# Graph message passing with a sorted scatter: relative destinations spread by DMA, two constant operands moved into PSUM

## The chip, the cores and the metric

One Trainium2 chip; the kernel runs on one core. The metric is device time in microseconds of that core, median of several runs. The profile is one further execution, taken by the hardware profiler.

## The reference, cut to what matters

200,000 edges of 64 attributes each, 12,500 nodes of 64 features, `src` and `dst` given per edge, the edges sorted by `dst`. The output is summed over `src` (called `dest` in the code of the reference), the features are gathered by `dst`.

```python
hidden_edge_emb = jnp.tanh(edge_emb @ W1 + b1) @ W2 + b2
msg = hidden_atom_emb[edge_list[:, 1]] * hidden_edge_emb
attn = jnp.exp(msg @ linear_coef)
dest = edge_list[:, 0]
num = jax.ops.segment_sum(msg * attn, dest, num_segments=n)
den = jax.ops.segment_sum(jnp.broadcast_to(attn, msg.shape), dest, num_segments=n)
return jnp.where(den > 0, num / den, num)
...
x = _layernorm(x + _L0_gnn_ref(...), axis=-1)
```

## The kernel before, in words

The edges are taken in 391 steps of 512 (128 partitions of J = 4). In each step the kernel makes 512 rows of 66 numbers (the message times its weight, the weight, and the low seven bits of `src`) and scatters them into a DRAM table that is sorted by blocks of 128 nodes (98 blocks). Later each block's rows are read back and summed by a matmul with a 0/1 matrix. The edges are cut into four parts (`BODIES`), each with its own table: while the steps of part c + 1 run, the blocks of part c are summed in between; the last part's blocks are summed in a tail, together with the division, the residual and the layer norm.

What each engine does in step s, in its order:

- SyncE loads `ed` (the edges' attributes, 128 KB, L414) and `win` (a window of 128 nodes' features, L416), each a ring of 4, and in every second step `rel_row` (the relative destinations of two steps, one partition, 2 KB, L423). It also reads the blocks back (`back_all`, L449; in the tail `back1`, L470) and clears tables.
- TensorE keeps running ranks of the rows in psRank (L573 to L590), transposes `ed` (L598), spreads 512 relative destinations to all partitions by a matmul of ones with `rel_row` into psRel (L602), makes h2 of the step before (L609, L611), gathers the features of the step before by a one-hot matmul (L619, psX), and makes h1 (L625). Between these, `middle()` puts the block sums in (L632; tail L656).
- VectorE finds the slots of the rows by a maximum over psRank (L923), compares psRel with the partition's number to get `onehot` (L926), multiplies psH2 by the gathered features (L931, called rows here), splits the next windows into bf16 pieces (L899, L904), makes `hot` by comparing the block numbers with an iota (L890), multiplies the rows by the coefficients (L942, `weighted`) and sums them (L945). For a block it adds the sum of an earlier one (L960) and makes the 0/1 matrix by comparing `iota_n` with the low bits that were read back (L952, called a pick here). The slots of step s wait until the rows that were scattered eight steps earlier from the same buffer have landed (L922).
- ScalarE copies out of PSUM, computes tanh and exp, and scales the rows (L757).
- GpSimd issues the scatter of step s - 2 as four indirect DMAs of 128 rows (L509), once ScalarE has made the rows. In the tail it does three elementwise operations for each group of seven blocks (L521 to L525).

The engines run through the same list of steps and are tied by semaphores alone; each works its instructions in order. All eight PSUM banks are in use: psT, psH1, psH2, psRel, psX and psRank are banks 0 to 5, and banks 6 and 7 take the block sums. In the tail, banks 0 to 3 take sums too (psTail).

Of the kernel before, what the change touches and what calls it, by code (L numbers as in the profile page):

```python
# [5 lines left out]
ALU = mybir.AluOpType  # L6
ACT = mybir.ActivationFunctionType
AX = mybir.AxisListType
F32 = mybir.dt.float32
BF16 = mybir.dt.bfloat16  # L10
# [3 lines left out]
P = 128  # L14
D = 64
J = 4
# [13 lines left out]
def node_sums_kernel(nc, x, src, dst, edge, W1, b1, W2, b2, coef, out):  # L30
# [39 lines left out]
    with ExitStack() as ctx:  # L70
        def sb(name, shape, dt=F32):
            return ctx.enter_context(nc.sbuf_tensor(name, shape, dt))

        def sem(name):
            return ctx.enter_context(nc.semaphore(name))
# [68 lines left out]
        win_low = sb("win_low", [P, RING, D], BF16)  # L144
        win_high = win[:, :, :].bitcast(BF16).rearrange("p u (f h) -> p u f h", h=2)[:, :, :, 1]
        win_middle = rest[:, :, :].bitcast(BF16).rearrange("p u (f h) -> p u f h", h=2)[:, :, :, 1]
        rel_row = sb("rel_row", [1, 2, 2 * GE], BF16)
        hot = sb("hot", [P, 2, J, NBK], BF16)
        slot = sb("slot", [P, UNROLL, J], U32)
        onehot = sb("onehot", [P, 2, GE], BF16)  # L150
# [35 lines left out]

        psT, psH1, psH2, psRel, psX, psRank = bank[:6]
        psSums = [bank[6], bank[7]]
        psTail = [[bank[0], bank[1]], [bank[2], bank[3]]]


        iotas = sem("iotas")
# [31 lines left out]
        h1_made = sem("h1_made")  # L224
        h1_ready = sem("h1_ready")
        h2_made = sem("h2_made")
        rel_spread = sem("rel_spread")
        onehot_ready = sem("onehot_ready")
        x_made = sem("x_made")
        x_ready = sem("x_ready")  # L230
# [152 lines left out]
        def _(sp):  # L383
# [17 lines left out]
            def step(s, u, i, middle):  # L401
                if not real(s):
                    return
                middle()
                last = isinstance(s, int) and s == NG - 1
                np_ = PL if last else P
                r = u % RING
                if r == 0:

                    n = min(RING, NG - s) if isinstance(s, int) else RING  # L410
                    step.bases = nc.values_load_multi_w_load_instructions(
                        base_row[0:1, bass.ds(s, n)], engines=[mybir.EngineType.SP], min_val=0, max_val=LAST_WINDOW)[1]
                late(sp, edT_made, s - RING + 1)
                sp.dma_start(ed[0:np_, r, :], edge[bass.ds(s * GE, np_ * J), :].rearrange("(p j) f -> p (j f)", j=J)).then_inc(ed_in[r], 16)  # L414
                late(sp, x_made, s - RING + 1)
                sp.dma_start(win[:, r, :], x[bass.ds(step.bases[r], P), :]).then_inc(win_in[r], 16)  # L416
                if isinstance(s, int) and s == 1:
                    sp.wait_ge(rel_out, 16)
                if u % 2 == 1 or last:


                    e0, n = (s, 1) if last else (s - 1, 2)
                    sp.dma_start(rel_row[0:1, r // 2, 0:n * GE],  # L423
                                 rel_dram[bass.ds(e0, n), :].rearrange("g e -> (g e)").rearrange("(a e) -> a e", a=1)).then_inc(rel_in[r // 2], 16)

            sp.wait_ge(iotas, 4 + PARTS)

# [123 lines left out]
        def _(pe):  # L551
            pe.wait_ge(src_float, 1)
            pe.wait_ge(consts, 1)
            for t in range(GT):
                n = min(P, T // J - t * P)
                for j in range(J):
                    m = pe.transpose(bank[t][:, j * P:j * P + n], src4f[0:n, t, j::J], ident[0:n, 0:n])
                m.then_inc(src_turned, 1)
            pe.wait_ge(src_back, GT)
            pe.wait_ge(matrices_in, 16 * 4)  # L560
# [4 lines left out]
            def step(s, u, i, middle):  # L565
# [19 lines left out]
                if have:  # L585
                    pe.wait_ge(hot_ready, s + 1)
                    o = hot[:, h, :, :]
                    m = pe.matmul(psRank[:, 0:J * NBK], count_own[:, :], o, start=False, stop=False, skip_group_check=True)  # L588
                    for j in range(J - 1):
                        m = pe.matmul(rank4[:, j + 1:J, :], ones_b[:, :], o[:, j:j + 1, :].to_broadcast([P, J - 1 - j, NBK]),  # L590
                                      start=False, stop=False, skip_group_check=True)
                    m.then_inc(rank_made, 1)
                    r = u % RING
                    use = i * (UNROLL // RING) + u // RING + 1
                    pe.wait_ge(ed_in[r], use * 16)

                    for a in range(2):
                        m = pe.transpose(psT[:, a * P:a * P + P], ed[:, r, a * P:a * P + P], ident[:, :])  # L598
                    m.then_inc(edT_made, 1)
                    pe.wait_ge(rel_in[r // 2], use * 16)  # L600
                    late(pe, onehot_ready, s)
                    pe.matmul(psRel[:, :], ones_b[0:1, :], rel_row[0:1, r // 2, h * GE:h * GE + GE],  # L602
                              start=True, stop=True).then_inc(rel_spread, 1)
                middle()
                if have_prev:
                    pe.wait_ge(h1_ready, s)
# [64 lines left out]
            run_steps(pe, step, block, drain)  # L671
            pe.wait_ge(windows_checked, 1)
            pe.wait_ge(x_ready, NG)
            pe.matmul(psX[:, 0:2], ones_f[:, :], viol[:, :], start=True, stop=True).then_inc(viol_made, 1)
            pe.wait_ge(sum_kept, TAIL)
            pe.wait_ge(part_counted, PARTS)
            pe.wait_ge(rows_ready, NG)
# [26 lines left out]
        def _(act):  # L704
# [14 lines left out]
            for t in range(GT):  # L719
                n = min(P, T // J - t * P)  # L720
                act.wait_ge(src_turned, t + 1)
                nc.scalar.copy(srcT[:, t * P * J:t * P * J + n * J].rearrange("p (g j) -> p j g", j=J),
                               bank[t][:, :].rearrange("p (j g) -> p j g", j=J)[:, :, 0:n]).then_inc(src_back, 1)
            for b in range(28, NB, 14):
                clear_first(act, b, 14)
            act.wait_ge(consts, 2)
# [101 lines left out]
        def _(dve):  # L828
# [27 lines left out]
            nc.vector.tensor_scalar(drop_own[:, :], ident[:, :], -BIG, None, ALU.mult).then_inc(consts, 1)  # L856

            dve.wait_ge(weights_in, 16 * 4)
            link(nc.vector.tensor_copy(b2h[:, :], b2f[:, :]))
            link(nc.vector.tensor_scalar(b2s[:, :], b2h[:, :], ident[0:3, 0:1], None, ALU.mult))  # L860
            for k in (1, 2):
# [20 lines left out]

            split_src(0)
            dve.wait_ge(low_ready, 1)
            coef_j = coef_b[:, :].rearrange("p (a f) -> p a f", a=1).to_broadcast([P, J, D])
            iota_j = iota_b[:, 0:NBK].rearrange("p (a b) -> p a b", a=1).to_broadcast([P, J, NBK])

            def make_hot(s, u):
# [17 lines left out]
            def step(s, u, i, middle):  # L906
# [13 lines left out]
                if real(s):  # L920
                    dve.wait_ge(rank_made, s + 1)
                    late(dve, scattered[u], i * (16 * J))  # L922
                    nc.vector.tensor_reduce(slot[:, u, :], psRank[:, 0:J * NBK].rearrange("p (j b) -> p j b", j=J), AX.X, ALU.max).then_inc(slot_ready, 1)  # L923
                    dve.wait_ge(rel_spread, s + 1)
                    late(dve, x_made, s - 1)
                    nc.vector.tensor_scalar(onehot[:, h, :], psRel[:, :], part[:, 0:1], None, ALU.is_equal).then_inc(onehot_ready, 1)  # L926
                middle()
                if real(s - 1):
                    dve.wait_ge(h2_made, s)
# [19 lines left out]
            def picks(to, low):  # L949

                shape = [P, to.shape[1], P]
                return nc.vector.tensor_tensor(to, iota_n[:, :].rearrange("p (a n) -> p a n", a=1).to_broadcast(shape),  # L952
                                               low.to_broadcast(shape), ALU.is_equal)

            def keep(g, b, u):
# [86 lines left out]
            dve.wait_ge(part_counted, PARTS)  # L1042
            nc.vector.tensor_reduce(limits[0:1, 0:PARTS], counts[0:1, :, :], AX.X, ALU.max)
            dve.wait_ge(viol_made, 1)
            nc.vector.tensor_reduce(limits[0:1, 2 * PARTS:2 * PARTS + 1], psX[0:1, 0:2], AX.X, ALU.max)
            link(nc.vector.tensor_reduce(limits[0:1, PARTS:2 * PARTS], counts[0:1, :, 0:NB - 1], AX.X, ALU.min))
            for c in range(PARTS):
                nc.vector.tensor_scalar(limits[0:1, c:c + 1], limits[0:1, c:c + 1], float(CAP[c] * P), None, ALU.is_gt)
# [75 lines left out]
```

## Time and profile before

| what | value |
|---|---|
| median of 3 runs | 2319.56 us (2296.25 to 2322.49) |
| profiled execution | 2301.51 us; its span 2298.3 us, mean granted TensorE clock 0.895 |
| busy: PE, weight loads, VectorE, ScalarE, GpSimd | 85%, 64%, 68%, 43%, 73% of the span |
| DMA queues of SP, of GpSimd | 147.96 MB and 52.95 MB; 25.5% and 7.2% of the DMA engines' span |

Busy time is the time in which an engine had an instruction in work; register, semaphore and DMA-issuing instructions of the other queues don't count. GpSimd's indirect DMAs do count: they last while GpSimd makes their descriptors, not until the rows land. Times are from the span's start.

### The profile page before, as it was taken

What the parts mean: (1) busy time and instruction counts of PE and PEld (TensorE: products, weight loads), DVE (VectorE), ACT (ScalarE), POOL (GpSimd) and SP (SyncE); (2) the same over time, 40 slices, a digit from 0 to 9 for tenths busy, and PEclk for the clock granted to TensorE, in tenths of its full rate; (3) what the DMA queues carried; (4) which work ended last, traced back from release to release, by engine and by line L of the source; (5) the groups of instructions that cost most, each with busy time, mean ns of one, the idle gap of its engine ahead of it and who ended that gap; (6) DMA issues with size and microseconds to landing.
All of it is one profiled execution on the core that took longest, in us unless ns stands there. A gap on an engine that the chain in (4) does not pass through costs nothing.

```text
span 2298.3 us, 56401 instructions
## 1 busy us (share of the span) xinstructions
PE 1963.9 (85%) x15969; PEld 1461.7 (64%) x15969; DVE 1573.7 (68%) x3590; ACT 985.8 (43%) x3870; POOL 1681.9 (73%) x1620
## 2 busy tenths in 40 slices
PE   2888778878799999999989998989988999888485
PEld 1555545545577777777756776766766887676474
DVE  4865555555677777767666876776857787776496
ACT  2644444443444444434443544443434444344055
POOL 1777777777777777777777777777777777777443
PEclk9988898897889888889888988998979999999798
DMA  5222222223433333333333333343423333332253
GB/s 145 67 72 71 65 72 65 65 72 87 127 97 96 92 101 93 95 97 102 82 92 86 102 102 88 99 104 88 106 68 102 99 104 106 96 94 61 82 136 82
DMA packets 273484, 210.20 MB, mean 91 GB/s; under 512 B 121373, under 2 KB 247409, under 8 KB 273408
## 3 DMA queue, kind: packets, MB, share of 16 engines
q1 hardware_dynamic: 203535, 147.96, 25.5%
q0 software_dynamic: 50048, 52.95, 7.2%
q10 hardware_dynamic: 19825, 8.39, 1.6%
q8 instruction: 34, 0.56, 0.1%
q14 instruction: 42, 0.34, 0.1%
HBM read 132.24 MB, written 76.88 MB: 91 GB/s over the span
## 4 chain that ended last, share of the span: by engine, by line
POOL 62%; issue 23%; PE 7%; DVE 4%; DMA 2%; ACT 1%; POOLq 1%; DVEq 0%; ACTq 0%; SPq 0%
POOL scattered_rows L509 62%; DVE index_f L952 2%; DMA scattered_rows<-rows,slot 2%; PE bank L656 1%; PE bank L611 1%; PE bank L625 1%; PE bank L632 1%; PE bank L619 1%; ACT rows L757 1%; PE bank L602 1%; PE bank L590 0%; PE bank L588 0%; PE bank L598 0%; POOLq L506 0%; PE bank L576 0%
## 5 line engine op out<-in xcount | busy, mean ns | idle before, releaser
L509 POOL DMA_INDIRECT scattered_rows<-rows,slot x1564 | 1619.2, 1035 | 526.2 <-issue 472.6
L923 DVE TENSOR_REDUCE slot<-bank 128x4 uint32<-128x396 f32 x391 | 222.4, 569 | 491.4 <-DMA scattered_rows<-rows,slot 432.6
L632 PEld LDWEIGHTS bank<-back_all,index_f 128*128 128x128 f32 x2940 | 405.6, 208 | 50.9 <-issue 31.8
L632 PE MATMUL bank<-back_all,index_f 128*128 128x65 f32 x2940 | 398.5, 287 | 17.2 <-DVE acc L960 17.2
L757 ACT ACTIVATE rows<-rows 128x64 f32<-128x64 f32 x1564 | 411.6, 337 | 0.1
L737 ACT COPY edT<-bank 128x256 f32<-128x256 f32 x391 | 145.4, 372 | 609.0 <-PE bank L598 606.0
L741 ACT COPY xg<-bank 128x256 f32<-128x256 f32 x391 | 145.6, 372 | 555.2 <-PE bank L619 546.4
L611 PEld LDWEIGHTS bank<-W2d,h 128*128 128x128 f32 x1564 | 230.7, 212 | 132.3 <-issue 127.2
L611 PE MATMUL bank<-W2d,h 128*128 128x128 f32 x1564 | 312.3, 328 | 0.0
L625 PE MATMUL bank<-edT,W1d 128*128 128x256 f32 x782 | 301.0, 470 | 0.5 <-ACT edT L737 0.5
L926 DVE TENSOR_SCALAR onehot<-bank,part 128x512 bf16<-128x512 f32 x391 | 290.6, 743 | 9.0 <-PE bank L602 8.9
L588 PE MATMUL bank<-hot,count_own 128*128 128x396 bf16 x391 | 142.5, 364 | 131.4 <-DVE hot L890 130.2
L931 DVE TENSOR_TENSOR rows<-bank,xg 128x256 f32<-128x256 f32 x391 | 164.0, 419 | 127.8 <-ACT xg L741 126.8
L952 DVE TENSOR_TENSOR index_f<-iota_n,back_all 128x640 f32<-128x640 f32 x294 | 240.5, 818 | 0.0
L890 DVE TENSOR_TENSOR hot<-iota_b,block_b 128x396 bf16<-128x396 bf16 x391 | 221.1, 566 | 0.0
L619 PE MATMUL bank<-win,onehot 128*128 128x64 bf16 x1564 | 210.3, 205 | 0.0
L619 PE MATMUL bank<-rest,onehot 128*128 128x64 bf16 x1564 | 210.2, 206 | 0.0
L619 PE MATMUL bank<-win_low,onehot 128*128 128x64 bf16 x1564 | 209.6, 205 | 0.0
L573 PE MATMUL bank<-hot,drop_own 128*128 128x396 bf16 x391 | 141.9, 363 | 76.5 <-DVE slot L923 76.2
L753 ACT ACTIVATE h<-bank,b1c 128x256 f32<-128x256 f32 x391 | 184.8, 473 | 31.7 <-PE bank L625 31.6
L590 PE MATMUL bank<-hot,ones_b 128*128 128x297 bf16 (+2 forms) x1173 | 182.0, 267 | 0.0
L576 PE MATMUL bank<-hot,ones_b 128*128 128x99 bf16 (+2 forms) x1173 | 180.4, 266 | 0.0
(114 smaller groups left out, 2945.3 us busy)
## 6 DMA issues: line engine op xcount, KB each, us to landing
ed<-in_edge_attr SPq DMA_DIRECT2D x390, 128.0 KB
back_all<-scattered_rows SPq DMA_DIRECT2D x294, 165.0 KB, 2.4
scattered_rows<-rows,slot POOLq DMA_INDIRECT x1564
scattered_rows<-zero SPq DMA_DIRECT2D x33, 396.0 KB
index_i<-scattered_rows SPq DMA_DIRECT2D x98, 132.0 KB, 2.1
win<-in_x SPq DMA_DIRECT2D x391, 32.0 KB
scattered_rows<-zero ACTq DMA_DIRECT2D x5, 693.0 KB, 13.7
rel_row<-relative_dst SPq DMA_DIRECT2D x195, 2.0 KB
```

The source lines that it names most:

```text
L509: nc.gpsimd.indirect_dma_start(out=rows_dram[:, :], out_offset=bass.IndirectOffsetOnAxis(ap=slot[:, v, j:j + 1], axis=0), in_=rows[:, v, j ...
L590: m = pe.matmul(rank4[:, j + 1:J, :], ones_b[:, :], o[:, j:j + 1, :].to_broadcast([P, J - 1 - j, NBK]), start=False, stop=False, skip_grou ...
L611: m = pe.matmul(o[:, a * P:a * P + P], h1[:, h1_, a * P:a * P + P], W2d[:, :], start=False, stop=(a == 1))
L619: m = pe.matmul(psX[:, j * D:j * D + D], onehot[:, h1_, j:GE:J], pieces[k], start=(k == 0), stop=(k == 2))
L625: pe.matmul(psH1[:, 0:2 * P], W1d[:, :], edT[:, h, :], start=True, stop=True).then_inc(h1_made, 1)
L632: m = pe.matmul(psSums[u % 2][:, 0:ACC], pick0[:, u % PR, k, :], back0[:, u, k, 0:ACC], start=(k == 0), stop=(k == CAP[c] - 1))
L753: nc.scalar.activation(h1[:, h, :], psH1[:, 0:2 * P], ACT.Tanh, bias=b1c[:, 0:1]).then_inc(h1_ready, 1)
L757: m = nc.scalar.mul(rows[:, v, j, 0:D], rows[:, v, j, 0:D], rows[:, v, j, ATT:ATT + 1])
L890: nc.vector.tensor_tensor(hot[:, u % 2, :, :], iota_j, block_b[:, bass.ds(s * J, J)].rearrange("p (j a) -> p j a", a=1).to_broadcast([P, J ...
L923: nc.vector.tensor_reduce(slot[:, u, :], psRank[:, 0:J * NBK].rearrange("p (j b) -> p j b", j=J), AX.X, ALU.max).then_inc(slot_ready, 1)
L926: nc.vector.tensor_scalar(onehot[:, h, :], psRel[:, :], part[:, 0:1], None, ALU.is_equal).then_inc(onehot_ready, 1)
L952: return nc.vector.tensor_tensor(to, iota_n[:, :].rearrange("p (a n) -> p a n", a=1).to_broadcast(shape), low.to_broadcast(shape), ALU.is_ ...
```

## The change

- The relative destinations of two steps are read by the same DMA queue into all 128 partitions (`rel_all`, each partition the same 1,024 bf16 numbers) instead of into one. VectorE's comparison (L926) reads them there, in bf16 from SBUF, and waits for the DMA itself (`rel_in`). The matmul that spread them, its bank psRel and the semaphore `rel_spread` go.
- Bank 3, which this frees, holds from the start a copy of `iota_n` and one of the coefficients (`iota_p`, `coef_p`). The picks (L952) and `weighted` (L942) read these instead of the copies in SBUF; their other operand stays in SBUF.
- What else used bank 3 moves: psTail takes bank 4 in its place, the transposes of `src` at the start too, and the sum of violations at the end goes through psRank instead of psX.

```diff
-        rel_row = sb("rel_row", [1, 2, 2 * GE], BF16)
+        rel_all = sb("rel_all", [P, 2, 2 * GE], BF16)
...
-        psTail = [[bank[0], bank[1]], [bank[2], bank[3]]]
+        psTail = [[bank[0], bank[1]], [bank[2], bank[4]]]
+        iota_p, coef_p = bank[3][:, 0:P], bank[3][:, P:P + D]
...
-                    sp.dma_start(rel_row[0:1, r // 2, 0:n * GE],
-                                 rel_dram[bass.ds(e0, n), :].rearrange("g e -> (g e)").rearrange("(a e) -> a e", a=1)).then_inc(rel_in[r // 2], 16)
+                    sp.dma_start(rel_all[:, r // 2, 0:n * GE],
+                                 rel_dram[bass.ds(e0, n), :].rearrange("g e -> (g e)").rearrange("(a e) -> a e", a=1).to_broadcast([P, n * GE])).then_inc(rel_in[r // 2], 16)
...
-                    m = pe.transpose(bank[t][:, j * P:j * P + n], src4f[0:n, t, j::J], ident[0:n, 0:n])
+                    m = pe.transpose(bank[t + t // 3][:, j * P:j * P + n], src4f[0:n, t, j::J], ident[0:n, 0:n])
...
-                    pe.wait_ge(rel_in[r // 2], use * 16)
-                    late(pe, onehot_ready, s)
-                    pe.matmul(psRel[:, :], ones_b[0:1, :], rel_row[0:1, r // 2, h * GE:h * GE + GE],
-                              start=True, stop=True).then_inc(rel_spread, 1)
...
-            pe.matmul(psX[:, 0:2], ones_f[:, :], viol[:, :], start=True, stop=True).then_inc(viol_made, 1)
+            pe.wait_ge(part_counted, PARTS)
+            pe.matmul(psRank[:, 0:2], ones_f[:, :], viol[:, :], start=True, stop=True).then_inc(viol_made, 1)
...
+            nc.vector.tensor_copy(coef_p, coef_b[:, :])
...
-            coef_j = coef_b[:, :].rearrange("p (a f) -> p a f", a=1).to_broadcast([P, J, D])
+            link(nc.vector.tensor_copy(iota_p, iota_n[:, :]))
+            coef_j = coef_p.rearrange("p (a f) -> p a f", a=1).to_broadcast([P, J, D])
...
-                    dve.wait_ge(rel_spread, s + 1)
+                    dve.wait_ge(rel_in[u % RING // 2], (i * (UNROLL // RING) + u // RING + 1) * 16)
                     late(dve, x_made, s - 1)
-                    nc.vector.tensor_scalar(onehot[:, h, :], psRel[:, :], part[:, 0:1], None, ALU.is_equal).then_inc(onehot_ready, 1)
+                    nc.vector.tensor_scalar(onehot[:, h, :], rel_all[:, u % RING // 2, h * GE:h * GE + GE], part[:, 0:1], None, ALU.is_equal).then_inc(onehot_ready, 1)
...
-                return nc.vector.tensor_tensor(to, iota_n[:, :].rearrange("p (a n) -> p a n", a=1).to_broadcast(shape),
+                return nc.vector.tensor_tensor(to, iota_p.rearrange("p (a n) -> p a n", a=1).to_broadcast(shape),
                                                low.to_broadcast(shape), ALU.is_equal)
```

## Rows read from the trace of the kernel before

**Rows 1.** The chain that ended last: shares of the span by engine.

```profile
POOL 62%; issue 23%; PE 7%; DVE 4%; DMA 2%; ACT 1%; POOLq 1%; DVEq 0%; ACTq 0%; SPq 0%
```

**Rows 2.** Line L509: duration in ns (min/median/max), first and last start in us.

```profile
L509 POOL DMA_INDIRECT scattered_rows<-rows,slot x1564: 963/967/1595, 58.2 to 2153.1; - x196
```

**Rows 3.** Timeline of GpSimd, 704 to 714: start, us, what, [idle before <-releaser].

```profile
705.79 1.54 POOL L509 DMA_INDIRECT scattered_rows<-rows,slot  x1 [0.30 <-issue]
...
712.80 1.30 POOL L509 DMA_INDIRECT scattered_rows<-rows,slot  x1 [0.30 <-issue]
```

**Rows 4.** Stages: length, busy (instructions) of PE, PEld, DVE, ACT, POOL; clock; DMA share.

```profile
60.00:590.00 530.00, 430.66 (x3288) 272.72 (x3288) 321.94 (x747) 249.17 (x958) 405.73 (x408) 0.87 0.27 72
590.00:1800.00 1210.00, 1105.79 (x8999) 843.74 (x8998) 859.65 (x1985) 518.71 (x2015) 936.06 (x899) 0.88 0.36 95
1800.00:2154.00 354.00, 303.21 (x2687) 240.47 (x2684) 252.14 (x596) 136.79 (x535) 275.94 (x257) 0.95 0.32 89
```

**Rows 5.** Timeline of VectorE, 704 to 714.

```profile
705.68 0.82 DVE L952 TENSOR_TENSOR index_f<-iota_n,back_all 128x640 f32<-128x640 f32 x1
...
712.69 0.56 DVE L890 TENSOR_TENSOR hot<-iota_b,block_b 128x396 bf16<-128x396 bf16 x1
```

**Rows 6.** Timeline of all engines, 404 to 420.

```profile
408.75 0.42 DVE L931 TENSOR_TENSOR rows<-bank,xg 128x256 f32<-128x256 f32 x1 [0.25 <-ACT xg L741]
408.79 0.97 POOL L509 DMA_INDIRECT scattered_rows<-rows,slot  x1 [0.30 <-issue]
408.92 0.28 SPq L423 DMA_DIRECT2D rel_row<-relative_dst  x1
...
418.04 0.74 DVE L926 TENSOR_SCALAR onehot<-bank,part 128x512 bf16<-128x512 f32 x1
```

**Rows 7.** Groups by line: count | busy us, mean ns of one | idle before.

```profile
L926 DVE TENSOR_SCALAR onehot<-bank,part 128x512 bf16<-128x512 f32 x391 | 290.6, 743 | 9.0 <-PE bank L602 8.9
L952 DVE TENSOR_TENSOR index_f<-iota_n,back_all 128x640 f32<-128x640 f32 x294 | 240.5, 818 | 0.0
L890 DVE TENSOR_TENSOR hot<-iota_b,block_b 128x396 bf16<-128x396 bf16 x391 | 221.1, 566 | 0.0
L942 DVE TENSOR_TENSOR weighted<-rows,coef_b 128x256 f32<-128x256 f32 x391 | 163.4, 418 | 0.1
L899 DVE TENSOR_TENSOR rest<-win 128x128 f32<-128x128 f32 x196 | 55.3, 282 | 14.8 <-DMA win<-in_x 14.6 <-issue 0.2
```

**Rows 8.** Timeline of all engines, 57.9 to 64.

```profile
58.00 0.42 DVE L878 TENSOR_SCALAR hiT<-srcT 128x512 int32<-128x512 int32 x1
58.20 1.24 POOL L509 DMA_INDIRECT scattered_rows<-rows,slot  x1 [49.66 <-ACT rows L757]
...
59.13 0.53 DVE L881 CAST low_f<-loT 128x512 f32<-128x512 int32 x1
...
62.29 0.97 POOL L509 DMA_INDIRECT scattered_rows<-rows,slot  x1 [0.30 <-issue]
...
62.73 0.17 DVE L878 TENSOR_SCALAR hiT<-srcT 128x32 int32<-128x32 int32 x1
...
63.11 0.17 DVE L881 CAST low_f<-loT 128x32 f32<-128x32 int32 x1
```

**Rows 9.** DMA issues: count, KB each, median us to landing.

```profile
back_all<-scattered_rows SPq DMA_DIRECT2D x294, 165.0 KB, 2.4
```

**Rows 10.** Timeline of VectorE, 2150 to 2235 (the tail).

```profile
2157.66 4.30 DVE L952 TENSOR_TENSOR index_f<-iota_n,index_i 128x512 f32<-128x512 f32 x7 [29.04 <-DMA index_i<-scattered_rows]
...
2200.91 2.85 DVE L952 TENSOR_TENSOR index_f<-iota_n,index_i 128x512 f32<-128x512 f32 x2
...
2204.43 3.24 DVE L952 TENSOR_TENSOR index_f<-iota_n,index_i 128x512 f32<-128x512 f32 x4
...
2230.71 3.24 DVE L952 TENSOR_TENSOR index_f<-iota_n,index_i 128x512 f32<-128x512 f32 x4
```

**Rows 11.** The chain that ended last, 2100 to 2299.

```profile
2169.09 6.12 PE bank L656 x56
```

More of the change, by code:

```diff
@@ L226, in node_sums_kernel @@
         h2_made = sem("h2_made")
-        rel_spread = sem("rel_spread")
         onehot_ready = sem("onehot_ready")
@@ L722, in _ @@
                 nc.scalar.copy(srcT[:, t * P * J:t * P * J + n * J].rearrange("p (g j) -> p j g", j=J),
-                               bank[t][:, :].rearrange("p (j g) -> p j g", j=J)[:, :, 0:n]).then_inc(src_back, 1)
+                               bank[t + t // 3][:, :].rearrange("p (j g) -> p j g", j=J)[:, :, 0:n]).then_inc(src_back, 1)
             for b in range(28, NB, 14):
@@ L1044, in _ @@
             dve.wait_ge(viol_made, 1)
-            nc.vector.tensor_reduce(limits[0:1, 2 * PARTS:2 * PARTS + 1], psX[0:1, 0:2], AX.X, ALU.max)
+            nc.vector.tensor_reduce(limits[0:1, 2 * PARTS:2 * PARTS + 1], psRank[0:1, 0:2], AX.X, ALU.max)
             link(nc.vector.tensor_reduce(limits[0:1, PARTS:2 * PARTS], counts[0:1, :, 0:NB - 1], AX.X, ALU.min))
```

## The prediction

> **What bounds the kernel now.** I read the chain of work that ended last first: GpSimd is 62% of it and issue time another 23%, so the kernel lasts as long as GpSimd needs to issue its indirect DMAs [rows 1]. The list of that one line then says how long one takes: 1564 of them, 963 ns at least, 967 ns in the median, 1595 ns at most [rows 2]. Most therefore run at a floor of 0.967 us, with 0.30 us of issue before each (the bracket behind every GpSimd row [rows 3]); four of them make a step, so no step is shorter than 4 x 1.27 = 5.08 us. What can be won is what stands above the floor.
>
> The busy time by stage shows where that is [rows 4]. Before 590 us, where no blocks are summed: 405.73 - 408 x 0.967 = 11.2 us above the floor, 27 ns a DMA. From 590 to 1800, one block a step: 936.06 - 899 x 0.967 = 66.7 us. From 1800 to 2154, up to one and a half blocks a step: 275.94 - 257 x 0.967 = 27.4 us. Together 105 us.
>
> The timelines say what causes it. An indirect DMA that began at 705.79 took 1.54 us [rows 3]; VectorE had begun a pick (iota_n against back_all, both in SBUF) at 705.68 and ended it at 706.50 [rows 5]. The DMA ended at 707.33, 0.83 us after the pick, as if it had started over there. The same holds at 712.80 (1.30 us) with the hot comparison of two SBUF operands, begun at 712.69 and over at 713.25. But at 408.79 a DMA took its plain 0.97 us although the product of L931 had begun at 408.75: that one reads psH2 from PSUM and only xg from SBUF [rows 6]. So an indirect DMA waits where it begins inside a VectorE instruction with two SBUF inputs, and not otherwise. VectorE and PE are not the bound: in the middle stage VectorE has 859.65 us of work in 1210, and PE, the busiest of the others, 1105.79 [rows 4].
>
> **The change, part by part.** *Picks and coefficients read PSUM.* Each becomes an instruction of L931's kind and stops delaying GpSimd. Price of the picks: in the two later stages 94.1 us stand above the floor; the other VectorE work would make 1156 x 27.5 ns = 31.8 us of it, as in the first stage, which leaves 62.3 us to the picks. The remaining 43.0 us I share by count times length squared (an instruction's chance to be met and the rest of it that is then waited for both grow with its length): weighted 391 x 0.418^2 = 68, hot 391 x 0.566^2 = 125, the window splits 196 x 0.282^2 twice, 31 [rows 7]. Weighted's part is 68/225 of it, 13.1 us. Released: 75 us, all of it on the path, since GpSimd is never without work in these stages.
>
> The operations themselves should not get slower: 256 elements with a PSUM operand took 0.42 us [rows 6], with none 0.418 [rows 7]. The Trainium skill (VectorE: DVE Perf Modes, "The TRN2 errata") gives a fixed 58 cycles to an SBUF source and 120 to a PSUM source, an estimated 65 ns more for each moved read, of which only the tail's 98 picks would count, 6 us. The trace does not agree, and the sum has nothing for it.
>
> *The one-hot compares bf16 from SBUF.* Now it is 0.743 us for 512 elements out of PSUM [rows 7]. VectorE's pace at one source from SBUF is seen in L878: 0.42 us for 512 elements, 0.17 for 32 [rows 8], 0.52 ns an element against 1.04 for L952 and L942 ((0.818 - 0.418)/384). At 1.04 the 512 elements are 0.53 of the 0.743; at 0.52 the whole would be 0.48 us. I take 0.48, between 0.743 if the pace does not change and something shorter for two 16-bit sides, which no row shows. That saves VectorE 0.26 us a step and buys nothing directly.
>
> But this pace may have its own collision. The only such operations beside indirect DMAs are four of L878 to L881 from 58.00 to 59.66: the DMA that began at 58.20 took 1.24 us, 0.27 too long, and the last of the four took 0.53 instead of 0.42; four short ones from 62.73 to 63.28 lay inside the DMA of 62.29, which took its 0.97 [rows 8]. So they collide when a DMA begins (or at some later instant), not throughout. If one instant of each DMA counts and phases are even, the one-hots cost 391 x 0.48^2/2/1.339 = 34 us (1.339 us is 2094/1564, the mean distance of two DMAs). Bounds: 0, if every one-hot starts just behind the begin of a DMA and ends before the next, and 34; if the whole length counted, 188 (a rival). I take 20.
>
> *Phases.* VectorE's order after the one-hot moves forward 0.26 us where it need not wait for xg. The hot comparison keeps two SBUF inputs. It now accounts for 125/225 x 43 = 24 us; at even phases it would be 391 x 0.566^2/2/1.339 = 47. It can lose up to 23, or gain as much. I take a loss of 6.
>
> *PE's spread matmul and its two waits go.* PE loses one matmul a step; it is not the bound, so nothing, and it gets the room that a shorter step needs: 91% busy at 5.4 us a step would otherwise be 96% at 5.1.
>
> *The DMA spreads to 128 partitions.* 196 transfers of 256 KB instead of 2 KB, 50 MB more, by the same queue, SP's, behind win and ahead of the next ed. Landing hides: the relative destinations issued at 408.92 were used at 418.04 [rows 6], 9.1 us later, and a block of 165 KB lands in 2.4 us [rows 9]. VectorE's one-hot now waits for that landing itself; queued behind it are L931, hot and weighted, and PE's x matmuls wait for it. DMA engines were 36% busy in the middle stage [rows 4]. Cost 0; without that cover it would be up to 2.4 us every second step, 1.2 a step, which VectorE's idle time (350 us over the 225 steps of the middle stage, 1.56 a step) would still take.
>
> *Startup, the violation sum through psRank, banks 3 and 4 exchanged:* two short copies before the first step against one matmul less in it; the new wait on part_counted is over long before the last scatter. 0, give or take 1 us.
>
> *The tail.* After 2186 VectorE sets the pace: from 2204.43 to 2230.71 are three groups of seven blocks, 8.76 us each [rows 10]. Four picks took 3.24 us there and two took 2.85, beside GpSimd's arithmetic, where seven undisturbed ones took 4.30, 0.614 each. Undisturbed, a group would save (3.24 - 2.46) + (2.85 - 1.23) = 2.4 us, to 6.4. PE is next: 56 rows, seven blocks, in 6.12 us [rows 11]; with seven transposes beside I estimate 6.8 us a group, and 7.7 if the granted clock fell to the 0.88 of the middle stage [rows 4]. Over some 10 groups 6.8 us saves 20 and 7.7 saves 11; I take 13, and 0 to 20 as bounds.
>
> **Sum.** -75 + 20 + 6 - 13 = -62 us. Against the profiled execution's own 2301.5 us (span 2298.3, 3.2 around it): 2240 us. That execution lies in the lower half of the runs shown (2296 to 2322, median 2319.56).
>
> **The rivals.** *The gain is handed back.* Hot at even phases (+23) and the one-hots at 34, with PE's clock holding the tail: -75 + 23 + 34 = -18, 2283 us. For it: VectorE's phase hangs on GpSimd's through the landings, so a shift can put hot just where a DMA begins. Against: hot costs half its even-phase price now, and where L931 waits for xg, as at 408.75 [rows 6], the wait takes the shift up.
>
> *The one-hot keeps its 0.74 us,* with one SBUF source and no collision: the change does not do the half it names, and the phases stay. -75 - 13: 2213 us. No row shows a bf16 comparison at a faster pace.
>
> *Slower: the fast comparison keeps GpSimd from its descriptors for its whole length,* not at an instant. Place: every one-hot, 391 of them; price 0.48 each, 188 us: -75 + 188 + 6 - 13 = +106, 2407 us. It turns the change into a loss from 0.21 us of stall a one-hot ((75 - 6 + 13)/391). The DMA of 58.20 speaks for a fifth of that (0.27 us against 1.2 us of such work), the one of 62.29 for none.
>
> *The stall is not caused by the two SBUF inputs.* Then nothing is released: 2301.5 + 20, 2320 us. The Trainium skill (SBUF — State Buffer, "Who interferes with whom") says, as an inference, that such an instruction takes only the shared read interface while descriptor generation needs the write interface, so that it should not stall these DMAs, and that the two-port modes do; by that rule this change gives away for nothing. The DMAs of 705.79 and 712.80 say otherwise.
>
> **How the numbers follow.** The forecast gets 0.55, the gain handed back 0.20, the unchanged one-hot 0.12, slower 0.07, nothing released 0.04, the rest unknown. 2% is about what a measurement of this kernel can tell from no change. The range goes from the unchanged one-hot with the full 20 us in the tail (2206, half a per cent off for scatter) to the handed-back gain with as much on top: 2195 to 2300. Faster by over 2%: nearly all of the forecast and the unchanged one-hot, 0.67; within: the handed-back gain, nothing released and the forecast's edge, 0.26; slower 0.07.
>
> **What would show it.** In the profile after, the indirect DMA's mean should fall from 1034 ns (1617.73/1564) to about 1000, with its median still 967; the picks and weighted should last as before and overlap plain 0.97 us DMAs; the one-hot 0.3 to 0.5 us; no wait of VectorE for the spread; a tail group near 7 us. Wrong it would be if the median itself rises (a stall in every DMA), if long DMAs now begin inside one-hots or hots as often as they did inside picks, or if GpSimd waits for ScalarE's rows.

## The result, and the profile after

| | before | after |
|---|---|---|
| median time, us | 2321.02 (2296.25 to 2326.68, 4 runs) | 2200.25 (2197.11 to 2203.06, 4 runs) |
| ratio | | 0.9494, 95% interval 0.9434 to 0.9555 |
| profiled execution: time, span, us | 2301.5, 2298.3 | 2198.89, 2195.8 |
| begin of the last indirect DMA, us | 2153.05 | 2067.4 |
| from there to the end of the span, us | 145.2 | 128.4 |

The kernel became faster by 5%. The prediction said 2240 us with a range of 2195 to 2300; the time lies in it, near its lower edge. Between the two profiled executions the gain is 102.6 us, 85.6 in the steps and 16.9 in the tail; everything below accounts for these 102.6. The medians lie 120.8 us apart, because the profiled execution of the kernel before was one of its shorter ones; no trace shows what its longer ones spent.

The chain of waits of the kernel after, by engine, is the answer to [rows 1]. GpSimd still bounds it:

```profile
POOL 61%; issue 23%; PE 7%; DVE 3%; ACT 2%; DMA 2%; POOLq 1%; DVEq 0%; ACTq 0%; SPq 0%
```

Its one costly line, as in [rows 2]: duration in ns (min/median/max), first and last start in us.

```profile
L509 POOL DMA_INDIRECT scattered_rows<-rows,slot x1564: 963/971/1389, 58.4 to 2067.4; - x196
```

The longest DMA fell from 1595 to 1389 ns, the mean from 1035 to 981. By stage, with the columns of [rows 4]:

```profile
60.00:590.00 530.00, 406.13 (x3211) 271.88 (x3211) 282.80 (x757) 251.50 (x966) 404.32 (x413) 0.88 0.37 100
590.00:1800.00 1210.00, 1072.96 (x9334) 859.03 (x9332) 817.18 (x2102) 545.61 (x2123) 923.02 (x943) 0.92 0.47 126
1800.00:2154.00 354.00, 297.29 (x2748) 259.31 (x2746) 247.24 (x614) 149.46 (x623) 232.13 (x236) 0.94 0.46 122
```

Above 967 ns a DMA stand now 404.32 - 413 x 0.967 = 4.9 us in the first stage (11.2 before) and 923.02 - 943 x 0.967 = 11.1 in the second (66.7 before). The last window now holds the end of the steps and the tail together.

The timeline of VectorE and GpSimd, 711.8 to 716.3, shows the mechanism in one step (answering [rows 3, 5]; each engine's other rows in between are left out):

```profile
711.85 0.41 DVE L941 TENSOR_TENSOR weighted<-rows,bank 128x256 f32<-128x256 f32 x1
...
712.06 0.97 POOL L509 DMA_INDIRECT scattered_rows<-rows,slot  x1 [0.30 <-issue]
...
712.76 0.82 DVE L951 TENSOR_TENSOR index_f<-bank,back_all 128x640 f32<-128x640 f32 x1
...
713.33 0.97 POOL L509 DMA_INDIRECT scattered_rows<-rows,slot  x1 [0.30 <-issue]
...
715.73 0.56 DVE L889 TENSOR_TENSOR hot<-iota_b,block_b 128x396 bf16<-128x396 bf16 x1
...
715.88 1.25 POOL L509 DMA_INDIRECT scattered_rows<-rows,slot  x1 [0.30 <-issue]
```

A DMA that begins inside the weighted product or inside a pick now takes its plain 0.97 us. One that begins inside hot, which still has two SBUF inputs, takes 1.25 and ends at 717.13, 0.84 us after hot's end at 716.29.

I booked, for each of the 1564 DMAs, what it took above 967 ns to the VectorE instruction in flight at its begin (us, and the number of DMAs; the last row is everything within 8 ns of the floor):

| in flight at the begin | before | after |
|---|---|---|
| pick | 60.5 (198) | 0.0 (1) |
| weighted | 13.7 (97) | 0.0 (1) |
| hot | 27.6 (99) | 13.9 (80) |
| window splits (rest, win_low) | 5.3 (62) | 1.5 (16) |
| one-hot | 0.0 | 2.5 (49) |
| none of these | 0.3 | 0.5 |
| under 8 ns each | -0.6 | 3.0 |
| sum | 106.9 | 21.4 |

The sum fell by 85.5 us, which is the 85.6 of the steps. This table is the measure used for the experiments below.

The DMAs did not move out of the way of picks and weighted. Counting every DMA that began inside one, delayed or not, there are 213 in picks and 135 in weighted before, 237 and 160 after. Hot too was met as often, 125 times before and 129 after; but before it had 0.41 us left in the mean when the DMA began, and after only 0.23.

VectorE's groups after, as in [rows 7]:

```profile
L951 DVE TENSOR_TENSOR index_f<-bank,back_all 128x640 f32<-128x640 f32 x294 | 240.2, 817 | 0.5 <-issue 0.3
...
L889 DVE TENSOR_TENSOR hot<-iota_b,block_b 128x396 bf16<-128x396 bf16 x391 | 219.5, 561 | 0.0
...
L941 DVE TENSOR_TENSOR weighted<-rows,bank 128x256 f32<-128x256 f32 x391 | 161.1, 412 | 0.1
...
L925 DVE TENSOR_SCALAR onehot<-rel_all,part 128x512 bf16<-128x512 bf16 x391 | 143.0, 366 | 0.0
...
L951 DVE TENSOR_TENSOR index_f<-bank,index_i 128x512 f32<-128x512 f32 x98 | 62.5, 681 | 36.5 <-DMA index_i<-scattered_rows 36.4
```

The one-hot is half as long as before. It waits for nothing (0.0 before it), so the spread DMA is always there in time. Two one-hots with the DMAs beside them, from the timeline of the kernel after around 1002 and 1014:

```profile
1002.01 0.34 DVE L925 TENSOR_SCALAR onehot<-rel_all,part 128x512 bf16<-128x512 bf16 x1
...
1002.19 1.00 POOL L509 DMA_INDIRECT scattered_rows<-rows,slot  x1 [0.30 <-issue]
...
1013.69 0.97 POOL L509 DMA_INDIRECT scattered_rows<-rows,slot  x1 [0.30 <-issue]
...
1014.19 0.56 DVE L925 TENSOR_SCALAR onehot<-rel_all,part 128x512 bf16<-128x512 bf16 x1
```

The one-hot in flight at the first DMA's begin costs that DMA 0.03 us. The other, which begins half a microsecond behind a DMA's begin, is itself stretched, to 0.56 us, and the DMA keeps its 0.97: there VectorE pays, and VectorE has time.

The DMA issues, as in [rows 9] (last column: median us from issue to landing, where the profile has it):

```profile
rel_all<-relative_dst SPq DMA_DIRECT2D x195, 256.0 KB
back_all<-scattered_rows SPq DMA_DIRECT2D x294, 165.0 KB, 3.4
```

A block (`back_all`), which goes by the same queue, lands 1.0 us later than before, and the picks still don't wait (0.5 us in 294). The tail, from VectorE's timeline 2100 to 2150, as in [rows 10]:

```profile
2108.23 2.48 DVE L951 TENSOR_TENSOR index_f<-bank,index_i 128x512 f32<-128x512 f32 x4
...
2115.23 2.55 DVE L951 TENSOR_TENSOR index_f<-bank,index_i 128x512 f32<-128x512 f32 x4
...
2143.41 2.53 DVE L951 TENSOR_TENSOR index_f<-bank,index_i 128x512 f32<-128x512 f32 x4
```

From 2108.23 to 2143.41 are five groups of 7.04 us (8.76 before).

### The profile page after: what moved, and what is told of

It is laid out like the page before. It is cut to its first block, busy times and chain, and to the rows that moved or that the text cites. A ratio compares the mean times of both kernels' runs of the same rounds, so it can differ in the third digit from the quotient of the medians.

```text
span 2195.8 us, 55271 instructions
## 1 busy us (share of the span) xinstructions
PE 1814.5 (83%) x15578; PEld 1420.4 (65%) x15578; DVE 1393.7 (63%) x3592; ACT 985.4 (45%) x3870; POOL 1583.9 (72%) x1620
## 4 chain that ended last, share of the span: by engine, by line
POOL 61%; issue 23%; PE 7%; DVE 3%; ACT 2%; DMA 2%; POOLq 1%; DVEq 0%; ACTq 0%; SPq 0%
POOL scattered_rows L509 60%; DMA scattered_rows<-rows,slot 2%; PE bank L652 2%; PE bank L607 1%; PE bank L628 1%; DVE index_f L951 1%; PE bank L615 1%; PE bank L621 1%; ACT rows L754 1%; ACT sq L779 1%; PE bank L590 0%; PE bank L588 0%; PE bank L598 0%; DVE hot L889 0%; PE bank L605 0%
## 5 line engine op out<-in xcount | busy, mean ns | idle before, releaser
L509 POOL DMA_INDIRECT scattered_rows<-rows,slot x1564 | 1533.8, 981 | 526.1 <-issue 469.8
L628 PEld LDWEIGHTS bank<-back_all,index_f 128*128 128x128 f32 x2940 | 385.6, 199 | 50.8 <-issue 36.6
L628 PE MATMUL bank<-back_all,index_f 128*128 128x65 f32 x2940 | 377.4, 277 | 25.1 <-DVE acc L959 25.0
L621 PE MATMUL bank<-edT,W1d 128*128 128x256 f32 x782 | 289.9, 455 | 1.5 <-ACT edT L734 1.5
L951 DVE TENSOR_TENSOR index_f<-bank,back_all 128x640 f32<-128x640 f32 x294 | 240.2, 817 | 0.5 <-issue 0.3
L573 PEld LDWEIGHTS bank<-hot,drop_own 128*128 128x128 bf16 x391 | 50.3, 129 | 213.6 <-DVE slot L922 209.8
L576 PE MATMUL bank<-hot,ones_b 128*128 128x99 bf16 (+2 forms) x1173 | 176.0, 261 | 0.0
## 6 DMA issues: line engine op xcount, KB each, us to landing
scattered_rows<-zero ACTq DMA_DIRECT2D x5, 693.0 KB, 13.1
```

The source lines that it names most:

```text
L509: nc.gpsimd.indirect_dma_start(out=rows_dram[:, :], out_offset=bass.IndirectOffsetOnAxis(ap=slot[:, v, j:j + 1], axis=0), in_=rows[:, v, j ...
L573: pe.matmul(psRank[:, 0:J * NBK], drop_own[:, :], o, start=False, stop=False, skip_group_check=True)
L621: pe.matmul(psH1[:, 0:2 * P], W1d[:, :], edT[:, h, :], start=True, stop=True).then_inc(h1_made, 1)
L628: m = pe.matmul(psSums[u % 2][:, 0:ACC], pick0[:, u % PR, k, :], back0[:, u, k, 0:ACC], start=(k == 0), stop=(k == CAP[c] - 1))
L951: return nc.vector.tensor_tensor(to, iota_p.rearrange("p (a n) -> p a n", a=1).to_broadcast(shape), low.to_broadcast(shape), ALU.is_equal)
```

## The experiments

Theory A: an indirect DMA that begins inside a VectorE instruction with two SBUF inputs is held until that instruction ends; moving one input to PSUM removes that stall, and nothing else in the change matters much. The rivals: the stall has another cause, or it is the shorter one-hot, through VectorE's time or its place, that pays.

The changed kernel's time is the one of the table above; the kernel before, taken again with each of the two sets of experiments, had medians of 2309.16 and 2319.17 us. So where two medians differ by a few us only, the stalls in the traces are the better evidence.

**Half a alone: relative destinations by DMA, picks and weighted on SBUF.** The edit to the changed kernel:

```
-            coef_j = coef_p.rearrange("p (a f) -> p a f", a=1).to_broadcast([P, J, D])
+            coef_j = coef_b[:, :].rearrange("p (a f) -> p a f", a=1).to_broadcast([P, J, D])
...
-                return nc.vector.tensor_tensor(to, iota_p.rearrange("p (a n) -> p a n", a=1).to_broadcast(shape),
+                return nc.vector.tensor_tensor(to, iota_n[:, :].rearrange("p (a n) -> p a n", a=1).to_broadcast(shape),
```

> The changed kernel with the picks (L951) and the weighted product (L941) back on their SBUF operands; the spread by DMA and the fast one-hot stay. Theory A (an indirect DMA that begins inside a VectorE instruction with two SBUF inputs waits for its end, and that is all the gain): the 75 us in the steps and the 17 us in the tail come back, mean of an indirect DMA near 1030 ns, 2280 to 2305 us. Theory B (the gain comes from the shorter one-hot and PE's missing matmul): the time stays, 2200 to 2220 us.

Measured: 2282.86 us (2277.9 to 2287.13), ratio 0.9872 [0.9835, 0.9909]. The DMA's group:

```profile
L509 POOL DMA_INDIRECT scattered_rows<-rows,slot x1564 | 1602.0, 1024 | 527.5 <-issue 470.1 <-ACT rows L754 57.4
```

Stalls: picks 47.8, weighted 19.1, hot 19.2, one-hot 1.9, 89.6 in all; the last DMA begins at 2137.0 and the tail is the old one (147 us). So the faster one-hot and the spread DMA give 17 of the 85 us in the steps (106.9 - 89.6), and the steps are shorter by just these stalls: 17.3 us from the first to the last DMA. The picks, whose code is that of the kernel before, lost 12.7 us of stalls and weighted gained 5.4, so what two unchanged instructions cost depends on where the DMAs meet them. Two rows of its timeline show such a stall:

```profile
711.49 0.42 DVE L941 TENSOR_TENSOR weighted<-rows,coef_b 128x256 f32<-128x256 f32 x1
...
711.72 1.03 POOL L509 DMA_INDIRECT scattered_rows<-rows,slot  x1 [0.30 <-issue]
```

The DMA ends at 712.75, 0.84 us after the product's end.

**Half b alone: constants in PSUM, relative destinations by PE.** PE's spread keeps its bank, so the constants take one of the two banks of the block sums:

```
-        psSums = [bank[6], bank[7]]
+        psSums = [bank[6], bank[6]]
+        psTurn = [bank[6], bank[5]]
+        iota_p, coef_p = bank[7][:, 0:P], bank[7][:, P:P + D]
...
-                late(pe, sum_kept, g - 1)
+                late(pe, sum_kept, g)
```

> The kernel before with the iota and the coefficients read from PSUM, and nothing else of the change: psRel, its matmul and the 0.74 us one-hot stay. The bank for the constants is bank 7; the block sums then have one bank instead of two in the steps, so the sum of a block waits for the one before to be kept. Theory A: 75 us in the steps and 17 in the tail, hot's 24 us remain: mean of an indirect DMA 985 to 995 ns, 2200 to 2220 us. Theory B: 2280 to 2310 us.

Measured: 3301.41 us (3291.68 to 3317.69), ratio 1.4296 [1.4224, 1.4368]. Missed by far. The waits of this kernel (total us, times, longest), and the group of its DMAs:

```profile
POOL scattered_rows L511 <- ACT rows L759: 1219.1, 259, 50.8
...
PE bank L634 <- DVE acc L964: 497.7, 291, 2.4
```

```profile
L511 POOL DMA_INDIRECT scattered_rows<-rows,slot x1564 | 1527.8, 977 | 1637.0 <-ACT rows L759 1219.1 <-issue 417.9
```

With one bank for the sums, PE waits for VectorE's keep in 291 of the 294 blocks, everything behind it on PE's queue waits too, PE becomes the bound (59% of the chain) and GpSimd starves. TensorE's granted clock, 0.87 up to 590 us as in the kernel before, was 0.64 from there to 2600, where PE waits for the keeps (0.88 from 590 to 1800 before): more of that time at the lower of its two levels, 1.2 and 2.4 GHz. So the total holds both the waits and a slower PE, and the trial is confounded for the total. What it does say: the picks' stalls are gone here too (mean 977 ns, though GpSimd now begins its DMAs elsewhere), and in its first stage, where no block is summed, hot's stalls are 10.3 us in 408 DMAs, against 6.9 in that stage before: they did not fall with the constants' move. And it shows why the bank that PE's spread gives back matters: without it the constants took one that the sums need.

**Weighted alone back on SBUF.** Only the first line of the first edit.

> The changed kernel with only the weighted product (L941) back on its SBUF coefficients. Theory A with weighted's share of 13 us: 2208 to 2216 us. If the picks alone made the stall: 2200 us, as the changed kernel.

Measured: 2213.61 us (2210.59 to 2215.22), ratio 0.9582 [0.9547, 0.9617]; 13.4 us above the changed kernel. Its groups:

```profile
L509 POOL DMA_INDIRECT scattered_rows<-rows,slot x1564 | 1546.0, 989 | 527.0 <-issue 471.3 <-ACT rows L754 55.7
...
L941 DVE TENSOR_TENSOR weighted<-rows,coef_b 128x256 f32<-128x256 f32 x391 | 164.1, 420 | 0.1
```

Weighted's stalls are back, 15.4 us in 94 DMAs, hot's nearly as before (14.9), and the time follows. One operand of one instruction is worth 13 us.

**Hot's iota from PSUM too.** This goes further than the change:

```
-            iota_j = iota_b[:, 0:NBK].rearrange("p (a b) -> p a b", a=1).to_broadcast([P, J, NBK])
+            iota_j = iota_p[:, 0:NBK].rearrange("p (a b) -> p a b", a=1).to_broadcast([P, J, NBK])
```

> The changed kernel with hot (L889) reading the PSUM copy of the iota too, in fp32, so that one of its two inputs is no longer in SBUF. Theory A: hot's stalls go, 14 us by the DMAs of the changed kernel that begin inside a hot, mean of an indirect DMA near 972 ns, 2184 to 2190 us. If the stalls only move to another instruction: 2200 us. If a mixed fp32 and bf16 comparison is slower on VectorE: nothing more, since VectorE has room.

Measured: 2181.17 us (2180.96 to 2181.36), ratio 0.9439 [0.9406, 0.9472], 19 us below the changed kernel and a little below what was expected.

```profile
L509 POOL DMA_INDIRECT scattered_rows<-rows,slot x1564 | 1515.2, 969 | 527.6 <-issue 460.2 <-ACT rows L754 67.4
...
L889 DVE TENSOR_TENSOR hot<-bank,block_b 128x396 bf16<-128x396 f32 x391 | 219.2, 561 | 0.0
```

Hot lasts the same 561 ns with one fp32 side from PSUM as with two bf16 sides from SBUF, and its stalls go from 13.9 to 0.0 us. In all 2.8 us stand above the floor, 18.6 fewer than in the changed kernel; besides hot's 13.9 these are 3.8 in the row "under 8 ns each" (-0.8 instead of 3.0) and 0.9 of the one-hot. This version beats both kernels; in its steps nearly all that is left is 1564 times 1.27 us of GpSimd.

**The tail's picks alone back on SBUF.**

```
-            def picks(to, low):
+            def picks(to, low, iota=None):
...
-                return nc.vector.tensor_tensor(to, iota_p.rearrange("p (a n) -> p a n", a=1).to_broadcast(shape),
+                return nc.vector.tensor_tensor(to, (iota_p if iota is None else iota).rearrange("p (a n) -> p a n", a=1).to_broadcast(shape),
...
-                    picks(pick1[:, k, :, :], back1[:, k, :, LOW:LOW + 1]).then_inc(pick_ready, 1)
+                    picks(pick1[:, k, :, :], back1[:, k, :, LOW:LOW + 1], iota_n[:, :]).then_inc(pick_ready, 1)
```

> The changed kernel with the picks of the tail alone back on the SBUF iota. Theory A (the 17 us that the tail lost come from its picks, which waited for GpSimd's arithmetic when both of their inputs lay in SBUF): the stretch after the last indirect DMA goes from 127 us back to about 144, the indirect DMAs keep their mean of 0.98 us, and the time is 2214 to 2220 us. Rival (the tail got shorter because of where VectorE and PE stand when it begins, or by the clock): the stretch stays within 3 us of 127 and the time at 2200.

Measured: 2223.45 us (2221.12 to 2228.03), ratio 0.958 [0.9551, 0.9609], 3 us above the expected range. VectorE's timeline in its tail:

```profile
2109.33 3.24 DVE L951 TENSOR_TENSOR index_f<-iota_n,index_i 128x512 f32<-128x512 f32 x4
...
2114.99 2.85 DVE L951 TENSOR_TENSOR index_f<-iota_n,index_i 128x512 f32<-128x512 f32 x2
...
2153.71 3.24 DVE L951 TENSOR_TENSOR index_f<-iota_n,index_i 128x512 f32<-128x512 f32 x4
```

The picks last 3.24 and 2.85 us again as in [rows 10], a group 8.88 us, and the tail is 148.3 us instead of 128.4. A like stall shows there with compute instructions of GpSimd, and in both directions: VectorE's picks and GpSimd's operations are both stretched. The group of GpSimd's first operation, here and then in the changed kernel:

```profile
L521 POOL TENSOR_TENSOR y<-acc,den 128x448 f32<-128x448 f32 x14 | 17.4, 1244 | 61.6 <-DVE den L1018 58.6 <-DMA out<-y 2.9
```

```profile
L521 POOL TENSOR_TENSOR y<-acc,den 128x448 f32<-128x448 f32 x14 | 13.1, 937 | 57.5 <-DVE den L1018 52.9 <-DMA out<-y 4.6
```

The other 3 us or so are in the steps, where hot's stalls came out at 18.1 instead of 13.9 with the same code.

**VectorE's order given back its length.** A copy that nobody uses stands behind each one-hot:

```
+        pad_x = sb("pad_x", [P, 5, D])
...
+                    nc.vector.tensor_copy(pad_x[:, :, :], coef_p.rearrange("p (a f) -> p a f", a=1).to_broadcast([P, 5, D]))
```

> The changed kernel with one more VectorE instruction behind each one-hot, a copy of 320 elements that reads PSUM and is used by nobody; it gives VectorE's order its old length back (about 0.4 us) without a second SBUF input. Theory A (the hot comparison's stalls fell from 27 to 14 us because VectorE's order moved forward and hot now begins less often inside the instant that counts): hot's stalls go back to 24 to 28 us, mean DMA about 990 ns, time 2208 to 2216 us. Rival (hot's stalls fell for another reason, such as fewer stalls elsewhere): they stay at 12 to 16 us and the time within 4 us of 2200. Second rival (VectorE's time is itself on the path): 0.4 us in each of 391 steps, up to 156 us more.

Measured: 2204.59 us (2201.98 to 2210.27), ratio 0.9505 [0.9475, 0.9535].

```profile
L510 POOL DMA_INDIRECT scattered_rows<-rows,slot x1564 | 1536.9, 983 | 528.0 <-issue 471.1 <-ACT rows L755 56.9
...
L927 DVE COPY pad_x<-bank 128x320 f32<-128x320 f32 x391 | 188.3, 482 | 0.0
```

188 us of VectorE work cost some 4 us: the second rival, that VectorE's time is on the path, is out. Hot's stalls rose to 18.4 us, short of the 24 to 28 of my theory and above the 12 to 16 of its rival. The rise from 13.9 is not clear of scatter, since the trial before this one had 18.1 with the changed kernel's own steps. So the shift of VectorE's order gave back a third of hot's fall in these executions, and perhaps nothing.

**The one-hot twice.** The same instruction is issued before the real one, into a spare tile:

```
+                    nc.vector.tensor_scalar(onehot_x[:, :], rel_all[:, u % RING // 2, h * GE:h * GE + GE], part[:, 0:1], None, ALU.is_equal)
                     nc.vector.tensor_scalar(onehot[:, h, :], rel_all[:, u % RING // 2, h * GE:h * GE + GE], part[:, 0:1], None, ALU.is_equal).then_inc(onehot_ready, 1)
```

> The changed kernel with each fast one-hot computed twice, the first time into a spare tile. Theory A (the one-hot delays GpSimd hardly at all: 2.5 us in 391): the doubled one costs at most 5 us by itself, and moves hot by 0.34 us, worth up to 14 us: 2200 to 2219 us, with stalls by one-hots under 8 us in all. Rival (a fast one-hot stops GpSimd for its whole length, and the present phases hide it): 391 times 0.34 us, about 134 us more, 2334 us.

Measured: 2202.19 us (2200.78 to 2203.42), ratio 0.9488 [0.9463, 0.9514].

```profile
L510 POOL DMA_INDIRECT scattered_rows<-rows,slot x1564 | 1535.9, 982 | 527.3 <-issue 461.0 <-ACT rows L755 66.2
...
L927 DVE TENSOR_SCALAR onehot<-rel_all,part 128x512 bf16<-128x512 bf16 x391 | 150.8, 386 | 0.0
...
L926 DVE TENSOR_SCALAR onehot_x<-rel_all,part 128x512 bf16<-128x512 bf16 x391 | 145.3, 372 | 0.0
```

782 fast one-hots cost GpSimd 6.1 us (95 DMAs), so a one-hot costs it 0.008 us in the mean, and the low price is not an accident of where the 391 stood. Here too the order was longer (a one-hot ends 0.26 us later behind slot's begin), and hot's stalls were 15.4.

**The padding with hot on PSUM.** Both edits together.

> The fastest version so far (the changed kernel whose hot comparison reads its iota from PSUM too, 2181 us) with the same padding copy behind each one-hot. Theory A (the padding costs only through the phase of an instruction with two SBUF inputs, of which hardly any is left): no change, 2179 to 2186 us, mean DMA 968 to 971 ns. Rival (VectorE's time is on the path): the same rise as the padding gave with hot on SBUF.

Measured: 2186.14 us (2185.78 to 2186.69), ratio 0.9417 [0.9392, 0.9442].

```profile
L510 POOL DMA_INDIRECT scattered_rows<-rows,slot x1564 | 1522.3, 973 | 526.9 <-issue 469.3 <-ACT rows L755 57.6
```

The time rose by 5.0 us over the version without the padding, 0.1 us above what theory A allowed, and the mean DMA is above it (973 against 968 to 971). That is the same rise as with hot on SBUF, as the rival said. But GpSimd's idle time did not rise (526.9 us before its DMAs against 527.6), so the 5 us are not waits for VectorE. The table tells where they are: one-hot 2.5 instead of 1.6, splits 2.6 instead of 1.5, and 4.4 instead of -0.8 in the row "under 8 ns each". So 5 of the 7 us are a floor that stood 4 ns higher in this execution, for most DMAs. What sets it stays open; kernels with and without the padding show either value (971 in the changed kernel, 967 with the first padding).

## Why the prediction was right or wrong

**The bound and the mechanism** were read rightly from [rows 1, 2, 4]. GpSimd was the bound and stayed it, and the time won in the steps is the stalls' fall, 85.5 of 85.6 us. One reading needs a correction. The prediction says of the DMA of 705.79 that it ended 0.83 us after the pick, as if it had started over; but a whole DMA takes 0.967. It is held with 0.84 us still to go, so the last 0.13 us of such an instruction cost nothing: in the kernel before, the 57 DMAs that began inside a pick, weighted or hot with less than 0.13 us of it left took at most 0.971 us.

**Released, -75.** Measured 60.5 + 13.7 = 74.2 us, all gone. The splitting by count times length squared gave weighted 13.1; the table says 13.7, and its return cost 13.4. The price holds for the order before: with the new one-hot in place, in half a alone, the same two instructions cost 47.8 + 19.1 = 66.9 us.

**The rival that two SBUF inputs are not the cause** is refuted: with one operand moved and nothing else, the stall of that very instruction goes (hot, 13.9 to 0.0 us) or comes back (weighted, 0.0 to 15.4). The Trainium skill (SBUF — State Buffer, "Who interferes with whom") infers that such an instruction leaves descriptor generation alone; here the measurement decides against it, for these indirect DMAs. The same section says that a VectorE instruction with at most one SBUF input, outside the two-port modes, does not contend with GpSimd, and there the trace agrees: picks and weighted from PSUM, 0.0 us.

**The one-hot's length, 0.48 us,** was too long: 345 ns in the median. L878's pace [rows 8] was the nearest row, but an int32 one; this comparison, with two 16-bit sides, took less.

**The one-hot's collision, +20,** is the first term that was mis-sized: 2.5 us. I took the rule of the two-input instructions (wait to the end, then start over) for the fast one-hot as well, and the DMA of 58.20 [rows 8] as its proof. It doesn't behave so: 80 DMAs began inside a one-hot and lost 0.03 us each in the mean, 0.12 at most, and a one-hot that begins 0.47 to 0.68 us behind a DMA's begin is itself the one that waits. Much of the 20 was not the rule, though: even by it, with the measured length and the 0.13 us that cost nothing, an estimate at even phases is 391 x (0.345 - 0.13)^2/2/1.339 = 7 us. The lower bound of that term, 0, was nearer. The slower rival, 0.48 us each, falls with it: twice the one-hots cost 3.6 us more, not 134.

**Phases, +6,** is the second: hot's stalls went down by 13.7 us and the splits' by 3.8, which I had not counted at all. The bound was 23 on either side, so the sign was open, and I chose the wrong one. Hot was met by as many DMAs as before, 129 against 125, but later in its course, with 0.23 us left instead of 0.41. The shift of the order itself is not shown to be the cause: given back its length, hot cost 18.4 us (the padding) and 15.4 (the doubled one-hot), against 27.6 before and 13.9 to 18.1 in two executions of the changed steps. In the middle stage the median slot, which opens VectorE's order, begins 0.95 us after a DMA's begin before and 0.62 after, and 0.62 with either of those two as well, although hot then follows slot by 1.68 and 1.58 us, nearly the 1.70 of before. So slot's own place against the DMAs moved. What moves it was not tried and stays open; half a alone, with a median of 0.82, already took hot to 19.2.

**The tail, -13:** -16.9, with a group of 7.04 us between the 6.8 and 7.7 named. The tail's picks alone, put back, return 19.9.

**What was costed at nothing** cost nothing: no wait of the one-hot for its DMA, the first indirect DMA at 58.4 instead of 58.2, DMA engines at 0.47 instead of 0.36 in the middle stage with blocks landing in 3.4 us instead of 2.4, still hidden. PE went from 1105.79 us for 899 DMAs to 1072.96 for 943 in that stage, at a granted clock of 0.92 instead of 0.88, so its room was real. **Moved reads at no cost** held: pick 817 against 818 ns, weighted 412 against 418, four tail picks 2.48 us. The larger fixed cost of PSUM sources in the Trainium skill (VectorE: DVE Perf Modes, "The TRN2 errata") is not seen in any of them, all with one input from PSUM and one from SBUF.

In sum, of the 40 us by which the forecast fell short, 17 are the one-hot's collision, 20 hot's phase, 4 the splits and 4 the tail, less some 4 for the floor of 971 ns. The likeliest case, 2240, was built on a collision that no row showed to be that large; the case without collision and without a loss by phase, which I had only as the unchanged one-hot (2213), was nearer. That the range held is partly luck: its lowest worked case was 2206, and 2200.25 lies under that, inside only by the half per cent added for scatter. Hot's gain, without which the time would have been some 14 us longer, was within that term's bounds but in no case that was added up; and from the median shown, 2319.56, instead of the profiled execution the same sum would have given 2258.

## What to carry to other kernels

Where GpSimd issues indirect DMAs all the time, count for each DMA what VectorE had in flight at its begin; a second SBUF input is paid there in GpSimd's time, and moving a constant operand to PSUM, which cost VectorE nothing here, took it away entirely. Ask which bank is free before such a move: taking one that double-buffers PE's sums made the kernel 43% slower, with a lower granted clock. A collision priced by analogy with another kind of instruction deserves both its bounds as cases of their own, with the lower one as likely as the upper.

## What was not expected of the hardware

- The rule is sharp, at both ends. In the kernel before, 416 DMAs began inside a pick, weighted or hot with at least 0.13 us of it left; 397 of them ended 0.84 us after it (0.835 to 0.853). The rows of the later kernels show the same: 717.13 against 716.29, 712.75 against 711.91. The other 19 began within 30 ns of the instruction's own begin: they took their plain 0.97 us, and the instruction lasted some 0.05 us longer.
- The fast bf16 one-hot is stretched from 345 to up to 587 ns where it begins 0.47 to 0.68 us behind a DMA's begin (52 times), and the DMA keeps its 0.97. The section on who interferes with whom says that the order of issue decides who blocks (the Trainium skill, SBUF — State Buffer); these rows agree as to who pays, with at most 0.24 us lost by the one that comes second, and nothing where it comes less than 0.46 us behind.
- The spread of the time went with the stalls: 2296 to 2327 us before, 2197 to 2203 after, 2180.96 to 2181.36 with hot on PSUM too. That the stalls' phases made the spread is an inference; the runs show only that both went together.
- The floor of an indirect DMA is 967 or 971 ns in the median from kernel to kernel with the same instruction, worth up to 5 us over 1564 of them, which is as much as the smallest differences above.
